# Merged softmax operations and a regrouped slot in a shifted-window attention and convolution kernel

## The diff under test

VectorE's bias addition, maximum, sum and reciprocal, which ran once for each of three units, run once for all three. ScalarE evicts the transposed probabilities of all units in one operation; TensorE transposes all units in one block after the first projection and attends in one block after the third. The slot functions of all engines are reordered to suit: ScalarE's tail products are issued earlier, its two evictions of V stand last, GpSimd sums the second share of the products at the end of the same slot, and the padding is done one slot later, in two parts. The exponentials, the subtraction and the normalisation stay per unit.

```diff
@@ -416,8 +416,8 @@
                 g = gidx(n, r)
                 pe.wait_ge(qk_out, upto(4, g, 4))
-                pe.wait_ge(biased, upto(3, g - 1, 3))
-                pe.wait_ge(pt_out, upto(3, g - 2, 3))
+                pe.wait_ge(biased, upto(1, g - 1, 1))
+                pe.wait_ge(pt_out, upto(1, g - 2, 1))
                 for w in range(WIN):
                     done = score(r, w, 2)
                     if w == WIN - 1:
@@ -440,22 +440,23 @@
                 score(r, WIN - 2, 5)
                 score(r, WIN - 1, 5).then_inc(s_done, 1)
-            def transpose_probs(n, r, u):
-                g = gidx(n, r)
-                pe.wait_ge(probs, upto(3, g, u + 1))
-                pe.wait_ge(biased, upto(3, g + 1, u + 1))
-                for pair in range(PAIRS):
-                    c0 = (u * WIN + 2 * pair) * 64
-                    last = nc.tensor.transpose(psS[:, u, pair * 128:pair * 128 + 128],
-                                               P[:, r % 2, c0:c0 + 128], ident[:, :])
+            def transpose_probs(n, r):
+                g = gidx(n, r)
+                pe.wait_ge(biased, upto(1, g + 1, 1))
+                for u in range(UNITS):
+                    pe.wait_ge(probs, upto(3, g, u + 1))
+                    for pair in range(PAIRS):
+                        c0 = (u * WIN + 2 * pair) * 64
+                        last = nc.tensor.transpose(psS[:, u, pair * 128:pair * 128 + 128],
+                                                   P[:, r % 2, c0:c0 + 128], ident[:, :])
                 last.then_inc(pt_done, 1)
             def attend(n, r, u):
                 g = gidx(n, r)
-                pe.wait_ge(pt_out, upto(3, g, u + 1))
+                pe.wait_ge(pt_out, upto(1, g, 1))
                 if u == 0:
                     pe.wait_ge(v_out, upto(2, g, 2))
@@ -550,12 +551,9 @@
                 if live(*b):
                     qk(*b, 0)
                 if live(*o):
-                    transpose_probs(*o, 0)
+                    transpose_probs(*o)
                 if live(*b):
                     qk(*b, 1)
-                if live(*o):
-                    attend(*o, 0)
-                    transpose_probs(*o, 1)
                 if closes(*e1):
                     averages(1, e1[0], 0, b)
                 if closes(*e2):
@@ -567,13 +565,11 @@
                 if live(*b):
                     qk(*b, 2)
                 if live(*o):
+                    attend(*o, 0)
                     attend(*o, 1)
-                    transpose_probs(*o, 2)
+                    attend(*o, 2)
                 if live(*b):
                     values(*b, 0)
-                if live(*o):
-                    attend(*o, 2)
-                if live(*b):
                     values(*b, 1)
             schedule(slot)
...
@@ -692,15 +688,14 @@
                 dst = P[:, r % 2, u * WIN * 64:(u + 1) * WIN * 64].rearrange("p (w j) -> p w j", j=64)[:, :, 0:L]
                 A(dst, sT[:, u, :].rearrange("p (w j) -> p w j", j=L), ACT.Exp).then_inc(exped, 1)
-            def evacuate_pt(n, r, u):
-                g = gidx(n, r)
-                act.wait_ge(pt_done, upto(3, g, u + 1))
-                if u == 0:
-                    act.wait_ge(av_done, upto(3, g - 1, 3))
-                src = psS[:, u, :].rearrange("p (s i) -> p s i", i=64)[:, :, 0:L]
-                A(PT[:, u, :].rearrange("p (s i) -> p s i", i=L), src, ACT.Copy).then_inc(pt_out, 1)
+            def evacuate_pt(n, r):
+                g = gidx(n, r)
+                act.wait_ge(pt_done, upto(1, g, 1))
+                act.wait_ge(av_done, upto(3, g - 1, 3))
+                src = psS[:, :, :].rearrange("p u (s i) -> p (u s) i", i=64)[:, :, 0:L]
+                A(PT[:, :, :].rearrange("p u (s i) -> p (u s) i", i=L), src, ACT.Copy).then_inc(pt_out, 1)
             def evacuate_o(n, r, tl):
                 g = gidx(n, r)
@@ -766,21 +761,19 @@
                 if live(*m):
                     normalise(*m, 0)
                     normalise(*m, 1)
+                    split(*m)
+                if tail:
+                    products(*c, c[1] % 2 * 2 + 0)
+                if live(*b):
+                    evacuate_qk(*b, 0)
                 if live(*s):
                     exponentials(*s, 0)
-                if live(*m):
-                    split(*m)
+                if live(*o):
+                    evacuate_pt(*o)
                 if live(*b):
-                    evacuate_qk(*b, 0)
-                if live(*o):
-                    evacuate_pt(*o, 0)
+                    evacuate_qk(*b, 1)
                 if live(*s):
                     exponentials(*s, 1)
-                if live(*b):
-                    evacuate_qk(*b, 1)
-                if live(*o):
-                    evacuate_pt(*o, 1)
-                if live(*s):
                     exponentials(*s, 2)
                 if closes(*e1):
                     take_averages(1, e1[0], 0, b)
@@ -792,19 +785,14 @@
                     take_averages(0, a2[0], 1, b)
                 if live(*b):
                     evacuate_qk(*b, 2)
-                if live(*o):
-                    evacuate_pt(*o, 2)
                 if tail:
-                    products(*c, c[1] % 2 * 2 + 0)
-                if live(*b):
-                    evacuate_v(*b, 0)
+                    products(*c, c[1] % 2 * 2 + 1)
                 if live(*o):
                     evacuate_o(*o, 0)
                     evacuate_o(*o, 1)
                 if live(*b):
+                    evacuate_v(*b, 0)
                     evacuate_v(*b, 1)
-                if tail:
-                    products(*c, c[1] % 2 * 2 + 1)
             def main_diagonals():
...
@@ -939,28 +927,7 @@
-            def pads(n):
...
+            def rows(n, R, C, fill, fixes, copy):
                 fill(x1main(n, 54, 1, 0, XW), 1, XW, 0)
                 fixes(5)
                 fill(x1tail(n, 64, 128, 26, 1, 0, XW), 1, XW, 1, 64)
...
+            def pads(n, part):
...
+                R, C = MAIN_ROWS, TAIL_ROWS
+                if part:
+                    return rows(n, R, C, fill, fixes, copy)
+                after(1, n, 11)
+                pool.wait_ge(resid, upto(4, gidx(n, STRIPS - 1), 4))
+                copy(x1main(n, 1, R - 2, 1, 3), x1main(n, 1, R - 2, 57, 3)).then_inc(fixed, 1)
+                copy(x1tail(n, 0, 128, 1, C - 2, 1, 3), x1tail(n, 0, 128, 1, C - 2, 57, 3)).then_inc(fixed, 1)
+                fixes(1)
+                fill(x1main(n, 0, R, 0, XW)[:, :, 0:58:57], R, 2, 0)
+                fixes(2)
+                fill(x1tail(n, 0, 128, 0, C, 0, XW)[:, :, 0:58:57], C, 2, 1)
+                fixes(4)
             def slot(n, r):
                 s, m, c = stage(n, r, LAG_SCORES), stage(n, r, LAG_NORM), stage(n, r, LAG_TAIL)
-                c1 = stage(n, r, LAG_TAIL + 1)
                 a1, a2 = stage(n, r, LAG_STATS + 1), stage(n, r, LAG_STATS + 2)
-                e1, e2 = stage(n, r, LAG_PROJ + 1), stage(n, r, LAG_PROJ + 2)
+                e1, e2, e3 = (stage(n, r, LAG_PROJ + k) for k in (1, 2, 3))
                 tail = streamed(*c, 2 * TAIL_DRAIN)
                 if live(*s):
                     centre(*s, 0)
                     centre(*s, 1)
-                if streamed(*c1, 2 * TAIL_DRAIN):
-                    add_products(*c1, c1[1] % 2 * 2 + 1)
-                if live(*s):
                     centre(*s, 2)
-                    normalise(*s, 0)
                 if tail:
                     add_products(*c, c[1] % 2 * 2 + 0)
+                if closes(*e3):
+                    pads(e3[0], 0)
                 if live(*s):
+                    normalise(*s, 0)
                     normalise(*s, 1)
                     normalise(*s, 2)
                 if live(*m):
@@ -1008,7 +998,10 @@
                     input_norm(a2[0])
                 if closes(*e2):
                     conv_weights(e2[0])
-                    pads(e2[0])
+                if closes(*e3):
+                    pads(e3[0], 1)
+                if tail:
+                    add_products(*c, c[1] % 2 * 2 + 1)
                 if (n, r) == (-1, STRIPS - 1):
                     tables()
@@ -1061,35 +1054,38 @@
                     v_.bn_stats(st1[:, 1, r, :], xtail(n, r, 0, 128)).then_inc(x_stats, 1)
                 v_.bn_stats(st1[:, 0, r, :], xmain(n, r)).then_inc(x_stats, 1 if r < STRIPS // 2 else 2)
-            def add_bias(n, r, u):
-                g = gidx(n, r)
-                dve.wait_ge(s_done, upto(3, g, u + 1))
+            def add_bias(n, r):
+                g = gidx(n, r)
+                dve.wait_ge(s_done, upto(3, g, 3))
+                dve.wait_ge(centred, upto(3, g - 1, 3))
+                dve.wait_ge(exped, upto(3, g - 1, 3))
                 if g == 0:
                     dve.wait_ge(bias_table, 1)
-                v_.tensor_tensor(sT[:, u, :], psS[:, u, 0:TOK], BM[:, int(r == STRIPS - 1), u, :],
+                v_.tensor_tensor(sT[:, :, :], psS[:, :, 0:TOK], BM[:, int(r == STRIPS - 1), :, :],
```

(87 more changed lines are left out.)

## The computation

```python
# layer 0: x is (64, 56, 56, 192), windows of L = 49 tokens
qkv = xw @ qkv_w + qkv_b
attn = einsum('bwihd,bwjhd->bwhij', q * HD ** -0.5, k) + bias + mask
attn = softmax(attn, axis=-1)
out = einsum('bwhij,bwjhd->bwihd', attn, v).reshape(B, NW, L, C) @ proj_w + proj_b
x = x + roll(out, (SHIFT, SHIFT))          # input was _gn(x)
# layer 1
x = x + depthwise_conv3x3(_gn(x), w) + b   # 'SAME' padding
```

## Baseline

| measure | value |
|---|---|
| time, median of 3 runs | 1059.71 us (1057.87 to 1079.25) |
| time of the profiled execution | 1058.13 us |
| span of its slowest core | 1056.1 us |
| spans of all cores | 1046.8 to 1056.1 us |
| PE busy | 914.1 us (87%), 15,696 matmuls |
| DVE busy | 836.4 us (79%) |
| ACT busy | 729.7 us (69%) |
| POOL busy | 691.6 us (65%) |

### Profiler output for the unedited kernel

How to read it: one execution, slowest core, us unless ns; L and a number is a source line. 1 busy time by engine, 2 the same in 40 slices (tenths; PEclk the granted TensorE clock), 3 DMA queues, 4 the chain that set the end, 5 groups by cost and what they waited for, 6 DMA issues and landing times. The chain is left out here.

```text
span 1056.1 us, 37484 instructions; the slowest of 8 cores (1046.8 to 1056.1 us)
## 1 busy us (share of the span) xinstructions
PE 914.1 (87%) x15696; PEld 714.5 (68%) x15696; DVE 836.4 (79%) x1800; ACT 729.7 (69%) x1467; POOL 691.6 (65%) x943
## 2 busy tenths in 40 slices
PE   1899999999989999899998999799998999796281
PEld 1677777877667777677776777677776777575241
DVE  3366665699877899689986999779986899788787
ACT  0576665678767888578775888578875788675442
POOL 0644444667675778677766777667776777775753
PEclk9999999999998999899998999899998999898586
DMA  7400003000300013000300003000000000000111
GB/s 196 131 3 2 3 2 94 3 14 23 118 26 16 26 40 105 18 16 27 117 27 16 18 26 118 19 24 27 26 26 16 18 27 27 18 25 25 44 44 70
DMA packets 18168, 42.77 MB, mean 40 GB/s; under 512 B 2896, under 2 KB 15440, under 8 KB 17104
## 3 DMA queue, kind: packets, MB, share of 16 engines
q1 hardware_dynamic: 16400, 39.00, 11.3%
q10 hardware_dynamic: 1600, 1.37, 0.6%
HBM read 20.64 MB, written 19.73 MB: 38 GB/s over the span
## 5 line engine op out<-in xcount | busy, mean ns | idle before, releaser
L894 POOL TENSOR_TENSOR yt<-yt,prod 128x448 f32<-128x448 f32 (+1 forms) x240 | 253.3, 1055 | 205.0 <-ACT prod L747 185.7
L1190 DVE SCALAR_TENSOR_TENSOR psC<-x1m,weff,psC 128x392 f32<-128x392 f32 (+1 forms) x434 | 273.0, 629 | 10.8 <-ACT psC L723 8.1
L865 POOL TENSOR_TENSOR sT<-sT,mx 128x392 f32<-128x392 f32 x192 | 160.3, 844 | 81.4 <-DVE mx L1078 78.4
L693 ACT ACTIVATE P<-sT 128x392 f32<-128x392 f32 x192 | 102.8, 536 | 124.6 <-POOL sT L865 124.4
L391 PE MATMUL psR<-xn,wm 128*128 128x400 f32 x384 | 172.3, 531 | 8.5 <-ACT nt L647 3.6
L872 POOL TENSOR_TENSOR P<-P,rc 128x392 f32<-128x392 f32 x192 | 160.7, 851 | 19.3 <-DVE rc L1092 19.3
L1071 DVE TENSOR_TENSOR sT<-psS,BM 128x392 f32<-128x392 f32 x192 | 107.4, 560 | 61.9 <-PE psS L412 59.4
L468 PE MATMUL psO<-PT,V 49*32 49x49 f32 x6144 | 110.1, 210 | 50.1 <-ACT PT L703 49.0
L468 PEld LDWEIGHTS psO<-PT,V 49*32 49x32 f32 x6144 | 83.0, 109 | 95.7 <-ACT PT L703 65.9
L747 ACT ACTIVATE prod<-x1t,weff 128x448 f32<-128x448 f32 (+1 forms) x240 | 139.1, 631 | 3.3 <-POOL yt L894 2.6
L391 PE MATMUL psR<-wm,xn 128*128 128x192 f32 x512 | 137.6, 351 | 0.4 <-ACT kt L675 0.4
(11 more groups left out here) (112 smaller groups left out, 1852.8 us busy)
## 6 DMA issues: line engine op xcount, KB each, us to landing
Xm<-in_x SPq DMA_DIRECT2D x7, 1568.0 KB, 8.5
out<-ym SPq DMA_DIRECT2D x55, 196.0 KB, 1.9
Xt<-in_x SPq DMA_DIRECT2D x16, 392.0 KB, 10.7
out<-yt SPq DMA_DIRECT2D x23, 224.0 KB, 2.1
Xm<-in_x SPq DMA_DIRECT2D x2, 784.0 KB, 11.4
out<-ym SPq DMA_DIRECT2D x7, 224.0 KB, 1.9
out<-yt SPq DMA_DIRECT2D x7, 140.0 KB, 1.8
out<-Xm SPq DMA_DIRECT2D x2, 224.0 KB, 2.2
```

Of the source, the lines that this page charges most:

```text
L865: TT(v, v, per_window(mx[:, u, :]), ALU.subtract).then_inc(centred, 1)
L894: TT(acc, acc, product(q, i), ALU.add).then_inc(conv_p, 1)
L1190: v_.scalar_tensor_tensor(out=out, in0=v, scalar=weff[:, n % 2, 0, tap:tap + 1], in1=acc, op0=ALU.mult, op1=ALU.add).then_inc(conv_m, 1)
```

## Timing with the edit

The edit saved 4.6% of the run time.

The changed kernel takes 1010.45 us (median of 4 runs, 1007.22 to 1012.88); its ratio to the kernel before is 0.9542, with a 95% interval of 0.9484 to 0.9599. That is 4.6%, near 48 us. Runs in which the cores of a die were granted a lower clock are left out of the ratios, so these are not ratios of all medians. The profiled execution's spans are 997.1 to 1010.7 us over the cores.

A forecast was written before the change was run, and what follows sets the result against it. TensorE was taken to set the pace, though not freely, with at most 1.7 us a strip to regain. 48 strips x 1.2 us give 58 us, less 1 us for each of seven images: net 51, so 1009 us, from 975 to 1046.

The forecast's parts named there:

- Attention waits for evictions that stand in line behind late exponentials: TensorE's gaps, 400 to 800 us: mostly attention's matmuls waiting 28.3 us for evicted probabilities, queued on ScalarE behind exponentials waiting for GpSimd.
- GpSimd waits for late products: GpSimd, 400 to 800 us: waits 54.3 us for products that ScalarE makes late; the change issues them earlier.
- TensorE needs 13.1 us a strip, so at most 1.7 can come back: TensorE, 400 to 800 us: strips take 14.8 us, 13.1 at the early rate; 1.7 is the most a better order returns.
- About 1.2 us a strip over 48 strips: Strips of the stretch where all stages run: about 1.2 of the 1.7 us come back, 58 us over 48 strips.
- Merging saves 1.3 us of VectorE a strip: VectorE: nine operations become three and three reciprocals one, at 0.15 to 0.2 us fixed part each, about 1.3 us less.
- ScalarE's joint eviction saves the 0.3 us: ScalarE: two evictions fewer a strip, 0.3 us less in fixed parts.
- The first subtraction starts later, off the path: First subtraction starts about 1.6 us later; normalised probabilities are needed only next slot, so this should lie off the path.
- Padding costs 1 us for each of seven images: Padding now ends just before the first convolution tap that needs it; 1 us lost for each of seven images.

## Looking back

### Why the prediction was right

The prediction said 1009 us, net 51 us less, because a better order would let TensorE run with fewer gaps; measured are 1010.45 us and a ratio of 0.9542. The main cause of the gain is the order of the work on three engines. Added to the kernel before, transposes and attention in blocks on TensorE gave a ratio of 0.9718; early tail products on ScalarE, with GpSimd's additions moved to suit, on top of that gave 0.9386. All parts of the change but the padding lead to 0.9421, and the padding in pieces to the 0.9542 of the changed kernel. In per cent of the time before: 2.8 and 3.3 gained, then 0.35 (its intervals touch) and 1.2 given back. Most of the gain lies in one strip of eight, the long one in which GpSimd does convolution weights or padding: in the third to seventh images it fell from 22.9 to 17.8 us in the mean, 25.6 of the 38.9 us that these images gained.

- Attention waits for evictions that stand in line behind late exponentials, and the change ends that: right, but narrower than it was put. Attention's matmuls waited 28.3 us in 400 before, 3.5 with the blocks alone and 0.0 in the changed kernel. From 250 to 850 us it was 37.1 us, of which 26.3 lay in the long strips, which an average does not show. And with the blocks alone the matmuls of the averages, ahead of attention in TensorE's line, waited 20.2 us in those strips instead (12.9 in the changed kernel), which is likely why the blocks alone gave 28 us and not the 45 or so that an end of the wait would be worth over the steady part.
- GpSimd waits for late products, and an order with earlier ones helps: right in its effect. The wait of 54.3 us in 400 (86.3 with the smaller additions, which the prediction did not count) went to none in the groups' list; putting this order back in the changed kernel cost 30 us. But there GpSimd waited only 1.9 us for products, and in the kernel with blocks and early products it waits 57.5 us in 400 for maxima instead. So GpSimd's waiting is not itself the cost; places in line are, that of GpSimd's additions ahead of its third subtraction or that of ScalarE's products, and no run separates the two.
- TensorE needs 13.1 us a strip, so at most 1.7 can come back: wrong as a bound, though it did no harm. The changed kernel passes 2010 matmuls in the early 100 us, so 245 take 12.2 us. The early stretch was not at a floor: it held the turns between small and large matmuls. With attention cut into three by projections, and no wait between, a strip there took 12.7 us instead of 12.1. The Trainium skill (TensorEngine Tiling (Array Packing), Key Properties) says that changing the tiling mode, and not just the tile, drains TensorE; the trace agrees with a drain in that a turn and back, from 49-row matmuls to 128-row ones, cost 0.32 us, but no run here separates the mode from the size of the matmuls.
- About 1.2 us a strip over 48 strips: the sum fits, its place does not. Strips with convolution that nothing holds up gained 0.4 us (13.5 to 13.1) and those without it 0.5, which the prediction left out; the rest came from the long strip (23.2 to 18.8 us in the fifth image) and a few others. The 1.2 of 1.7 was a choice that no row gave.
- Merging saves 1.3 us of VectorE a strip: measured 1.06 to 1.14 (5.58 before, 5.49 with the changed kernel's operations taken apart, 4.43 merged). The Trainium skill (VectorE: DVE Perf Modes, Rules for kernel authors) advises fewer operations rather than fewer semaphores, and in VectorE's busy time the trace agrees. ScalarE's joint eviction saves the 0.3 us that were put down for it (1.15 us for three of 0.49). But no gain in time is seen from it: the kernel with blocks and early products and all operations per unit takes 994.02 us, the one with the merged operations, the joint eviction, VectorE's new order and the same whole padding 996.0, with intervals that touch. Undoing the merge inside the changed kernel cost 13 us, where each operation still waits for all three units. That merging takes back by its later start what it saves is not shown, but the waits from 250 to 850 us fit it: the sum waits 25.3 us for exponentials where it waits 8.7 per unit, and TensorE's projections wait 17.2 us for VectorE instead of 8.2.
- The first subtraction starts later, off the path: right as far as TensorE's transposes go, which show no wait for probabilities from 400 to 800 us. GpSimd's normalisation does wait, 105.9 us for reciprocals from 250 to 850 us and 5.2 before.
- Padding costs 1 us for each of seven images: the right sign, the mis-sized term. Putting the padding back whole made the changed kernel about 13 us faster, 996.0 us. ScalarE's first tap waits for the last padded row, 23.9 us in five images from 250 to 850 us, and TensorE then loses time twice, idle and at a lower clock (0.82 in the fifth image's long strip).

In sum: 58 us less from the order and the merging were forecast, and 61 measured (0.0579 x 1058, padding whole); 7 us back for the padding, and 13 measured. The kind of change that would pay was foreseen. That the time came within 2 us is luck in part: merging added nothing that could be measured, the gain lay mostly in strips that the sum did not single out, and the two deviations nearly cancel.

### What to carry to other kernels

Where engines run in order, look for the operation that holds up a line of others (here GpSimd's additions, which waited for late products, ahead of the subtractions that exponentials and then evictions need) and move it to where its operands and its users leave room; this and keeping small matmuls together gave all of the gain here. Merged operations saved VectorE 1.1 us a strip here and no time that could be measured, and they delay the first unit, so they want a test apart from the reordering. Split an average by period before reading it: one strip in eight held the largest wait, and moving part of its cause, the padding, one slot on only moved the wait.

### What the hardware showed beyond what was expected

In the changed kernel a turn from attention's small matmuls (49 x 32 weights) to a projection's (128 x 128) and back cost 0.32 us of TensorE with every operand ready, 0.6 us a strip without convolution for two such turns (12.1 to 12.7 us).

A short wait on ScalarE was paid twice on TensorE. In the changed kernel's long strip TensorE was idle 2.63 us (18.79 - 16.16), and its matmuls took 3.24 us longer than as many in the strip ahead, with the granted clock at 0.82 and partly at the level of 1.2 GHz, against 1.00 and 2.4 GHz.
